# A fused attention and feed-forward kernel: one remainder modulo 512 bytes for all large buffers, a second gate/up block moved ahead, the last tile in two halves, and revised orders

## The chip, the cores and the metric

The kernel runs on one core of one Trainium2 chip. The time is the device time of one execution in microseconds; lower is better. PE is the tensor engine (PEld its weight loads), DVE the vector engine, ACT the scalar engine, POOL the GpSimd engine, and SP the engine that issues most of the DMAs.

## The reference

The input x is 2 x 512 x 512 in float32, a residual stream that passes four stages. In each, the last axis is normalized (mean off, divided by the root of the variance plus 1e-5) and the stage's result is added to x.

```
x = x + attention_a(ln(x))   # one head of 128: qkv = ln(x) @ Wqkv + b; softmax(q k^T / sqrt(128)) v @ Wo + bo
x = x + ffn(ln(x))           # gate, up: 512 -> 1376; inner = trunc(clip(silu(g) * u * 128, -128, 127))
                             # out = trunc(clip(inner @ w_down.T * 128, -128, 127))
x = x + attention_b(ln(x))   # 32 query heads, 8 key/value heads of 128, rotary embedding, causal,
                             # scores scaled by key ranges for later rows
x = x + ffn(ln(x))           # the same weights again
```

## The kernel before

x stays on the chip as eight tiles of 128 rows (NT = 8; four per batch). Each matrix operand is kept as two parts, hi (rounded to the fp32r type that PE takes) and lo (what is left), and a product is three matmuls: lo x hi, hi x lo, hi x hi (`product`, L1078 to L1080; `staged`, L1086 and L1089, does the same with the lo part awaited late). Layer norm of a tile: DVE's statistics (L834, L828, L830), POOL's power (L540), DVE's centering into xn_tmp (L840), four PE transposes (L1098), ACT's xn_hi (L646) and DVE's xn_lo (L846).

Weights come by DMA into six slots `raw`; ACT makes the hi part (L640), POOL the lo part (L533), and for the down weights DVE makes both (L915, L918). SP issues the loads in one order (`load`, `ffn`), each waiting until its slot has been consumed.

**Memory.** `sb` places the buffers one behind the other in each partition, rounded up to 32 bytes. In order: x, xn_hi, xn_lo, ident, raw; then stats, mv, vare, rstd, mhalf (192, 64, 32, 32 and 32 bytes); then xn_tmp, the tables, the gate/up weights wgu, the down weights wd, inner, and the f_ buffers. The buffers of the first attention (aw, aqk, av, a_p, apt, ao) and of the second (wq, wo, qT, k, pt, o, v, prob) lie over these, with a_bias (32 bytes) behind aw and a_nmax, a_sum, a_rec (32 bytes each) behind a_p. Every other buffer named here is a multiple of 512 bytes. Moving and stationary operands of a matmul in the profile's names: "bank<-xn_hi,wq_lo" moves xn_hi over the loaded wq_lo.

**Order of work.** The five engines run programs of their own, tied by semaphores. Each engine's order is a table written out by hand: PE_A, POOL_A, ACT_A and DVE_A for the first attention (and the norm and first gate/up blocks behind it), PE_FIRST and its like for the start of the second attention, PE_UNIT and its like for one unit of it. A unit is one key/value head for one batch: its q (L1078 to L1080 with wq), kv, transposed keys (kt), scores s(k, h), transposes of the probabilities t(k, kt) (L1314), the product with v, pv(k, kt), with pt_hi on ACT (L796) and pt_lo on DVE (L1043), and the output projection y(k) with wo. `walk` runs 8 groups of two units, 16 in all, each about 48 us. LAST_TURN ends it.

**Feed-forward.** There are NI = 11 chunks of 128 inner columns. For chunk i and batch b PE forms gate and up in banks 2b and 2b+1, 12 matmuls of 512 columns each (`gate_up`); ACT takes the Silu (L706), DVE the gated product f_z (L932); ACT's magnitude and sign (L698, L699), DVE's `truncate` (L898, L901, L906), POOL's product with the sign (L552) and DVE's `quantized` (L924) give inner. Then the down projection: per tile 22 matmuls of 512 columns (L1226, L1228), magnitude, truncate, sign product, DVE's add into x (L952), and in the last stage the store (L295). In the first feed-forward the first chunk's four blocks stand in PE_A: ("gu", b, t), t = 0 gate, t = 1 up. Block 0 of batch 0 precedes the transposes of tiles 4 to 7, the other three follow them.

## Time and profile before

| | us |
|---|---|
| median of 3 runs | 1199.08 (1199.05 to 1202.38) |
| the profiled execution, its own time | 1198.79 |
| its span | 1196.9 |
| PE busy | 1166.4 (97%), 6008 matmuls |
| DVE busy | 826.2 (69%) |
| ACT busy | 651.8 (54%) |
| POOL busy | 455.9 (38%) |
| chain that ended last, by engine | PE 90%, DVE 6% |

Each row of a timeline gives the start of an instruction and its duration. A matmul's duration (0.39 us for 512 columns) overlaps that of the next; how fast PE runs is read from the distance of starts. The granted clock is 1.00 for 2.4 GHz and 0.5 for 1.2 GHz.

By stage: first attention to 66 us, norm and first gate/up blocks to 76, feed-forward gate/up to 189 and down to 240, second attention to 1030, second feed-forward to the end (its down projection from 1146).

### The profile page before, as it was taken

The numbers are of one execution on the slowest core, as the hardware profiler recorded it, in microseconds if no ns is written. First come the engines' busy times: TensorE is split into PE (matmuls) and PEld (weight loads), VectorE is DVE, ScalarE is ACT, GpSimd is POOL, SyncE is SP. The second block draws the span as 40 slices with busy tenths as digits, with TensorE's granted clock in tenths as the row PEclk, the third lists the DMA queues.
The fourth block names the chain that finished last, engine by engine and source line by source line (L and its number), as shares of the span: only waits on it lengthen the run. The fifth ranks groups of instructions, "written<-read, shape, count | busy, mean of one in ns | idle before, by whom it ended". The sixth has DMA issues, their size and how long they took to land.

```text
span 1196.9 us, 19479 instructions
## 1 busy us (share of the span) xinstructions
PE 1166.4 (97%) x6008; PEld 969.4 (81%) x6008; DVE 826.2 (69%) x2056; ACT 651.8 (54%) x1491; POOL 455.9 (38%) x379
## 2 busy tenths in 40 slices
PE   7989999989999999999999999999999999999997
PEld 6668888777888888888888888888888877788886
DVE  6677666987666676676666766766668687667654
ACT  3634433337656666665765765766666667434421
POOL 5324442554433433422522532443343240344422
PEclk8999999999999999999999999999999999999999
DMA  5102111101101100100210110110110010022101
GB/s 188 46 27 80 53 61 44 45 10 45 36 10 36 45 10 22 53 13 0 61 26 0 53 35 0 41 37 9 35 44 9 19 45 1 27 80 79 35 18 53
DMA packets 24666, 45.76 MB, mean 38 GB/s; under 512 B 2864, under 2 KB 2864, under 8 KB 24624
## 3 DMA queue, kind: packets, MB, share of 16 engines
q1 hardware_dynamic: 23760, 43.92, 12.4%
q10 hardware_dynamic: 864, 1.31, 0.3%
q8 instruction: 23, 0.38, 0.1%
q14 instruction: 19, 0.16, 0.0%
HBM read 43.12 MB, written 2.10 MB: 38 GB/s over the span
## 4 chain that ended last, share of the span: by engine, by line
PE 90%; DVE 6%; issue 1%; POOL 1%; ACT 1%; DMA 0%; POOLq 0%; SPq 0%; DVEq 0%; ACTq 0%
PE bank L1078 18%; PE bank L1079 18%; PE bank L1080 18%; PE bank L1086 16%; PE bank L1089 9%; PE bank L1314 6%; PE bank L1228 2%; PE bank L1226 2%; DVE xn_tmp L840 1%; PE bank L1098 1%; PE bank L1290 1%; DVE stats L834 1%; DVE xn_lo L846 1%; POOL rstd L540 0%; DMA raw<-weights 0%
## 5 line engine op out<-in xcount | busy, mean ns | idle before, releaser
L597 POOL TENSOR_TENSOR rq_cos<-rq_cos,rq_sin 128x512 f32<-128x512 f32 x64 | 82.6, 1291 | 313.3 <-DVE rq_sin L1014 313.3
L787 ACT ACTIVATE prob<-prob,nmax 128x128 f32<-128x128 f32 (+3 forms) x256 | 142.8, 558 | 60.2 <-DVE nmax L1035 60.1
L1043 DVE TENSOR_TENSOR pt_lo<-bank,pt_hi 128x512 fp32r<-128x512 f32 x160 | 110.3, 689 | 61.9 <-ACT pt_hi L796 58.7
L739 ACT ACTIVATE prob<-prob,rec 128x128 f32<-128x128 f32 (+3 forms) x256 | 138.8, 554 | 20.7 <-DVE rec L1059 20.4
L796 ACT ACTIVATE pt_hi<-bank 128x512 fp32r<-128x512 f32 x160 | 94.6, 591 | 99.3 <-PE bank L1314 99.3
L552 POOL TENSOR_TENSOR f_val<-f_val,f_sgn 128x512 f32<-128x512 f32 x60 | 77.6, 1293 | 185.8 <-DVE f_val L906 185.8
L1078 PE MATMUL bank<-xn_hi,wgu_lo 128*128 128x512 f32 x352 | 140.3, 399 | 0.1
L1079 PE MATMUL bank<-xn_lo,wgu_hi 128*128 128x512 f32 x352 | 139.9, 398 | 0.0
L1080 PE MATMUL bank<-xn_hi,wgu_hi 128*128 128x512 f32 x352 | 139.8, 397 | 0.0
L1059 DVE RECIPROCAL rec<-esum 128x1 f32<-128x1 f32 x256 | 40.9, 160 | 98.0 <-ACT prob L787 51.5
L1078 PE MATMUL bank<-xn_hi,wq_lo 128*128 128x512 f32 x256 | 102.9, 402 | 1.9 <-DVE v_lo L991 1.9
L1035 DVE CUSTOM_DVE_ANT_0 prob<-bank,tab_m 128x256 f32<-128x256 f32 (+2 forms) x192 | 104.3, 543 | 0.0
L1080 PE MATMUL bank<-xn_hi,wq_hi 128*128 128x512 f32 x256 | 101.3, 396 | 0.0
L1079 PE MATMUL bank<-xn_lo,wq_hi 128*128 128x512 f32 x256 | 101.3, 396 | 0.0
L1086 PE MATMUL bank<-wo_lo,o_hi 128*128 128x512 f32 x256 | 100.3, 392 | 0.0
L1086 PE MATMUL bank<-wo_hi,o_hi 128*128 128x512 f32 x256 | 100.0, 391 | 0.0
L603 POOL TENSOR_TENSOR qT_lo<-rq_cos,qT_hi 128x512 fp32r<-128x512 f32 x64 | 82.9, 1296 | 34.6 <-ACT qT_hi L777 34.6
L1314 PE MATMUL bank<-ident,prob 128*128 128x128 f32 x640 | 93.4, 272 | 1.7 <-ACT prob L739 1.7
L1078 PE MATMUL bank<-k_hi,qT_lo 128*128 128x256 f32 (+2 forms) x256 | 89.5, 350 | 1.8 <-DVE k_lo L1003 1.1
L1314 PEld LDWEIGHTS bank<-ident,prob 128*128 128x128 f32 x640 | 77.1, 140 | 15.2 <-ACT prob L739 3.1
L698 ACT ACTIVATE f_abs<-f_z 128x512 f32<-128x512 f32 x44 | 27.8, 632 | 111.8 <-DVE f_z L932 111.8
L1080 PE MATMUL bank<-k_hi,qT_hi 128*128 128x256 f32 (+2 forms) x256 | 82.7, 323 | 0.0
(145 smaller groups left out, 3040.5 us busy)
## 6 DMA issues: line engine op xcount, KB each, us to landing
raw<-weights SPq DMA_DIRECT2D x149, 256.0 KB, 2.7
out<-x SPq DMA_DIRECT2D x8, 256.0 KB, 2.0
x<-x ACTq DMA_DIRECT2D x4, 256.0 KB, 5.7
x<-x SPq DMA_DIRECT2D x4, 256.0 KB, 5.5
tab_q<-rope_q SPq DMA_DIRECT2D x1, 512.0 KB, 4.0
tab_k<-rope_k SPq DMA_DIRECT2D x1, 512.0 KB, 5.1
tab_m<-masks SPq DMA_DIRECT2D x1, 384.0 KB, 6.0
raw<-weights ACTq DMA_DIRECT2D x1, 256.0 KB, 6.3
```

The lines of the kernel that those rows point to most:

```text
L603: pool.tensor_tensor(qT_lo[:, b, h, :], rq_cos[:, h % 2, :], qT_hi[:, b, h, :].bitcast(F32), ALU.subtract).then_inc(q_lo, 1)
L739: act.activation(prob[k % 2][:, h, 0:w], prob[k % 2][:, h, 0:w], ACT.Copy, scale=rec[:, k, h:h + 1]).then_inc(norm_done, 1)
L787: act.activation(prob[k % 2][:, h, 0:w], prob[k % 2][:, h, 0:w], ACT.Exp, bias=nmax[:, k, h:h + 1], scale=-1.0, accum_out=esum[:, k, h:h + ...
L796: act.activation(pt_hi[:, par, :], bank[5 + par][:], ACT.Copy).then_inc(pth_done, 1)
L1035: dve.tensor_tensor_reduce(p_out, src, causal[:, 512 - w:512], -SCALE, -LOWEST, ALU.add, ALU.min, nmax[:, k, h:h + 1]).then_inc(min_done, 1)
L1043: dve.tensor_tensor(pt_lo[:, par, :], bank[5 + par][:], pt_hi[:, par, :].bitcast(F32), ALU.subtract).then_inc(ptl_done, 1)
L1078: pe.matmul(out_ap, s_lo, m_hi, start=start and i == 0, stop=False)
L1079: pe.matmul(out_ap, s_hi, m_lo, start=False, stop=False)
L1080: r = pe.matmul(out_ap, s_hi, m_hi, start=False, stop=stop and i == n - 1)
L1086: pe.matmul(out_ap, a, b, start=start and i == 0, stop=False)
L1089: r = pe.matmul(out_ap, a, b, start=False, stop=stop and i == len(lo_terms) - 1)
L1314: r = pe.transpose(bank[5 + par][:, P * h:P * h + P], prob[k % 2][:, h, P * kt:P * kt + P], ident[:])
```

## The change

The small buffers stats and mv move ahead of x, and x then starts at a multiple of 128 bytes; vare, rstd and mhalf move behind the f_ buffers, a_bias, a_nmax, a_sum and a_rec to the end of their region. With that all large buffers have the same remainder modulo 512. The first feed-forward's second chunk of batch 0 (gate and up: ("gu", 0, 2) and ("gu", 0, 3)) moves into the first-stage tables, between the transposes of tiles 6 and 7 and behind them, before batch 1's first chunk; its Silu and gated product of chunk 0 get steps of their own, and the splits of its weights move to the tables of POOL and ACT. The last tile of the last down projection is computed in two halves of 256 columns in banks 6 and 7, each with its own magnitude, truncation, sign product (on DVE instead of POOL), add and store. All tables are reordered; the diff shows those parts of them that the text speaks of.

```diff
@@ -67,16 +67,14 @@
+        stats = sb("stats", [P, NT, 6])
+        mv = sb("mv", [P, NT, 2])
+        place[0] = -(-place[0] // P) * P
...
-        stats = sb("stats", [P, NT, 6])
-        mv = sb("mv", [P, NT, 2])
-        vare = sb("vare", [P, NT, 1])
-        rstd = sb("rstd", [P, NT, 1])
-        mhalf = sb("mhalf", [P, TB, 1])
...
@@ -99,12 +97,15 @@
+        vare = sb("vare", [P, NT, 1])
+        rstd = sb("rstd", [P, NT, 1])
+        mhalf = sb("mhalf", [P, TB, 1])
+        small_end = place[0]
...
-        a_bias = sb("a_bias", [P, 3])
...
@@ -112,14 +113,15 @@
-        a_nmax = sb("a_nmax", [P, NT])
-        a_sum = sb("a_sum", [P, NT])
-        a_rec = sb("a_rec", [P, NT])
...
+        a_bias = sb("a_bias", [P, 3])
+        a_nmax = sb("a_nmax", [P, NT])
+        a_sum = sb("a_sum", [P, NT])
+        a_rec = sb("a_rec", [P, NT])
...
@@ -290,10 +292,13 @@
-            for t in range(NT):
+            for t in range(NT - 1):
...
-            sp.wait_ge(stored, 16 * NT)
+            for half in range(2):
+                sp.wait_ge(f_res, 2 * NT + half)
+                sp.dma_start(out_t[:, NT - 1, C_HALF[half]], x[:, NT - 1, C_HALF[half]]).then_inc(stored, 16)
+            sp.wait_ge(stored, 16 * (NT + 1))
...
@@ -317,68 +322,67 @@
         PE_UNIT = [
-            ("s", 0, (0, 0)), ("kv", 1, 0), ("s", 0, (0, 1)), ("pv", -1, (2, 2)), ("kv", 1, 1),
-            ("t", -1, (3, 0)), ("s", 0, (0, 2)), ("kv", 1, 2), ("y", -1, 2), ("t", -1, (3, 1)),
-            ("pv", -1, (3, 0)), ("s", 0, (0, 3)), ("pv", -1, (3, 1)), ("t", -1, (3, 2)), ("kv", 1, 3),
-            ("ln", 0, ("t", 3, 0)), ("s", 0, (1, 0)), ("t", -1, (3, 3)), ("pv", -1, (3, 2)), ("q", 1, (0, 0)),
...
-            ("q", 1, (1, 0)), ("ln", 0, ("t", 3, 2)), ("kt", 1, 0), ("s", 0, (2, 1)), ("t", 0, (1, 0)),
-            ("t", 0, (1, 1)), ("q", 1, (1, 1)), ("q", 1, (2, 0)), ("s", 0, (2, 2)), ("s", 0, (2, 3)),
...
+            ("kv", 1, 0), ("s", 0, (0, 0)), ("s", 0, (0, 1)), ("pv", -1, (2, 2)), ("kv", 1, 1),
+            ("s", 0, (0, 2)), ("t", -1, (3, 0)), ("t", -1, (3, 1)), ("kv", 1, 2), ("y", -1, 2),
+            ("pv", -1, (3, 0)), ("t", -1, (3, 2)), ("s", 0, (0, 3)), ("pv", -1, (3, 1)), ("kv", 1, 3),
+            ("s", 0, (1, 0)), ("t", -1, (3, 3)), ("pv", -1, (3, 2)), ("q", 1, (0, 0)), ("s", 0, (1, 1)),
...
+            ("t", 0, (1, 0)), ("q", 1, (1, 1)), ("q", 1, (2, 0)), ("s", 0, (2, 2)), ("s", 0, (2, 3)),
+            ("t", 0, (1, 1)), ("ln", 0, ("t", 3, 3)), ("pv", 0, (1, 0)), ("q", 1, (2, 1)), ("pv", 0, (1, 1)),
...
         PE_FIRST = [
-            ("kv", 0, 0), ("q", 0, (0, 0)), ("ln", 0, ("t", 2, 5)), ("q", 0, (0, 1)), ("kv", 0, 1),
-            ("q", 0, (1, 0)), ("q", 0, (1, 1)), ("kv", 0, 2), ("ln", 0, ("t", 2, 6)), ("kv", 0, 3),
-            ("ln", 0, ("t", 2, 7)), ("q", 0, (2, 0)), ("q", 0, (2, 1)), ("q", 0, (3, 0)), ("kt", 0, 0),
-            ("q", 0, (3, 1)),
+            ("kv", 0, 0), ("q", 0, (0, 0)), ("ln", 0, ("t", 2, 5)), ("kv", 0, 1), ("q", 0, (0, 1)),
+            ("q", 0, (1, 0)), ("q", 0, (1, 1)), ("kv", 0, 2), ("ln", 0, ("t", 2, 6)), ("ln", 0, ("t", 2, 7)),
+            ("kv", 0, 3), ("q", 0, (2, 0)), ("q", 0, (2, 1)), ("kt", 0, 0), ("q", 0, (3, 0)), ("q", 0, (3, 1)),
...
@@ -387,12 +391,12 @@
         DVE_FIRST = [
-            ("q", 0, (0, 1)), ("ln", 0, ("a", 2, 7)), ("q", 0, (1, 1)), ("ln", 0, ("b", 2, 7)),
+            ("ln", 0, ("a", 2, 7)), ("q", 0, (0, 1)), ("ln", 0, ("b", 2, 7)), ("q", 0, (1, 1)),
...
@@ -465,55 +469,56 @@
         PE_A = [
...
-            ("y", 1, 1), ("y", 1, 2), ("y", 1, 3), ("gu", 0, 0), ("ln", 1, 4), ("ln", 1, 5), ("ln", 1, 6),
-            ("ln", 1, 7), ("gu", 0, 1), ("gu", 1, 0), ("gu", 1, 1),
+            ("y", 1, 1), ("y", 1, 2), ("y", 1, 3), ("gu", 0, 0), ("ln", 1, 4), ("gu", 0, 1), ("ln", 1, 5),
+            ("ln", 1, 6), ("gu", 0, 2), ("ln", 1, 7), ("gu", 0, 3), ("gu", 1, 0), ("gu", 1, 1),
...
         POOL_A = [
-            ("aw", 0, 1), ("pow", 0, 4), ("pow", 0, 5), ("aw", 0, 2), ("pow", 0, 6), ("pow", 0, 7),
-            ("bo", 0, 1), ("bo", 0, 2), ("bo", 0, 3), ("bo", 0, 4), ("aw", 0, 3), ("bo", 0, 5), ("bo", 0, 6),
-            ("bo", 0, 7), ("gu", 0, 0), ("pow", 1, 0), ("pow", 1, 1), ("pow", 1, 2), ("pow", 1, 3),
-            ("pow", 1, 4), ("pow", 1, 5), ("pow", 1, 6), ("pow", 1, 7),
+            ("aw", 0, 1), ("bo", 0, 1), ("pow", 0, 4), ("aw", 0, 2), ("pow", 0, 5), ("pow", 0, 6),
+            ("pow", 0, 7), ("aw", 0, 3), ("gu", 0, 0), ("bo", 0, 2), ("bo", 0, 3), ("bo", 0, 4), ("bo", 0, 5),
+            ("bo", 0, 6), ("bo", 0, 7), ("pow", 1, 0), ("pow", 1, 1), ("pow", 1, 2), ("gu", 0, 1),
+            ("pow", 1, 3), ("pow", 1, 4), ("pow", 1, 5), ("pow", 1, 6), ("pow", 1, 7),
...
@@ -559,7 +564,7 @@
-                    if not last:
+                    if not (last or n == 0 and isinstance(i, int) and i == 0):
...
@@ -615,7 +620,7 @@
-                    gu_lo(0, 0, 0)
+                    gu_lo(0, t, t)
...
@@ -661,7 +666,10 @@
-                    gu_hi(0, 0, 0)
+                    gu_hi(0, t, t)
+                elif what == "silu":
+                    act.wait_ge(f_gate, 1)
+                    silu(0)
...
@@ -691,21 +699,26 @@
+            def silu(b):
+                act.activation(f_sil[:, b, :], bank[2 * b][:], ACT.Silu, scale=1.0 / 128.0)\
+                   .then_inc(f_silu, 1)
+
...
-                        act.wait_ge(f_gate, done + b + 1)
-                        act.activation(f_sil[:, b, :], bank[2 * b][:], ACT.Silu, scale=1.0 / 128.0)\
-                           .then_inc(f_silu, 1)
-                        if b == 0 and not last:
+                        first = n == 0 and isinstance(i, int) and i == 0
+                        act.wait_ge(f_gate, done + b + (2 if first and b else 1))
+                        if not (first and b == 0):
+                            silu(b)
+                        if b == 0 and not last and not first:
...
@@ -804,6 +817,10 @@
+            act.wait_ge(f_sgd, f_steps + NB * NI + NT - 2)
+            for half in range(2):
+                act.wait_ge(f_y, 2 * NT + half)
+                magnitude(1, bank[6 + half][:, C_HALF[half]], 128.0, C_HALF[half])
...
@@ -884,27 +901,35 @@
+                elif what == "z":
+                    dve.wait_ge(f_silu, 1)
+                    dve.wait_ge(f_up, 1)
+                    gated(0)
...
+            def gated(b):
+                dve.tensor_tensor(f_z[:, b, :], bank[2 * b + 1][:], f_sil[:, b, :], ALU.mult)\
+                   .then_inc(f_zd, 1)
+
...
@@ -927,10 +952,11 @@
-                        dve.wait_ge(f_silu, done + 1)
-                        dve.wait_ge(f_up, done + 1)
-                        dve.tensor_tensor(f_z[:, b, :], bank[2 * b + 1][:], f_sil[:, b, :], ALU.mult)\
-                           .then_inc(f_zd, 1)
+                        first = n == 0 and isinstance(i, int) and i == 0
+                        if not (first and b == 0):
+                            dve.wait_ge(f_silu, done + 1)
+                            dve.wait_ge(f_up, done + (2 if first else 1))
+                            gated(b)
...
@@ -947,12 +973,20 @@
-                def add(t):
-                    dve.wait_ge(f_sgd, f_steps * n + NB * NI + t + 1)
-                    dve.scalar_tensor_tensor(out=x[:, t, :], in0=f_val[:, t % 2, :], scalar=127.0,
-                                             in1=x[:, t, :], op0=ALU.min, op1=ALU.add).then_inc(f_res, 1)
-
-                for t in range(NT):
+                def add(t, count=0, cols=slice(0, C)):
+                    dve.wait_ge(f_sgd, count or f_steps * n + NB * NI + t + 1)
+                    dve.scalar_tensor_tensor(out=x[:, t, cols], in0=f_val[:, t % 2, cols], scalar=127.0,
+                                             in1=x[:, t, cols], op0=ALU.min, op1=ALU.add).then_inc(f_res, 1)
+
+                def last_half(half):
+                    count = f_steps * 2 + half
+                    truncate(count, 1, C_HALF[half])
+                    dve.wait_ge(f_vald, count)
+                    dve.tensor_tensor(f_val[:, 1, C_HALF[half]], f_val[:, 1, C_HALF[half]],
+                                      f_sgn[:, 1, C_HALF[half]], ALU.mult).then_inc(f_sgd, 1)
+                    add(NT - 1, count, C_HALF[half])
+
+                for t in range(NT - n):
...
@@ -961,6 +995,9 @@
+                if n:
+                    last_half(0)
+                    last_half(1)
...
@@ -1170,10 +1207,14 @@
-                    pe.wait_ge(lo_done, lo_f[0] + 2)
-                    pe.wait_ge(ln_lo, NT + TB * (b + 1))
-                    pe.wait_ge(*(((a_ol, 1), (a_lo, 4)) if b == 0 else ((a_res, NT - 1), (a_ol, NB)))[t])
-                    gate_up(b, t, 0, 0, bank[2 * b + t][:], (f_gate, f_up)[t])
+                    i, j = divmod(t, 2)
+                    pe.wait_ge(lo_done, lo_f[0] + 2 * i + 2)
+                    if i == 0:
+                        pe.wait_ge(ln_lo, NT + TB * (b + 1))
+                        pe.wait_ge(*(((a_ol, 1), (a_lo, 4)) if b == 0 else ((a_res, NT - 1), (a_ol, NB)))[j])
+                    else:
+                        pe.wait_ge(f_zd, 1)
+                    gate_up(b, j, i, i, bank[2 * b + j][:], (f_gate, f_up)[j])
...
@@ -1190,6 +1231,8 @@
+                            if n == 0 and isinstance(i, int) and i == 1 and b == 0:
+                                continue
...
@@ -1217,17 +1260,19 @@
-                    for i in range(NI):
-                        if n == 0 and t > 2 and i == 4:
-                            norm(2, [t - 3])
-                        if t == 0 and i == NI - 1:
-                            pe.wait_ge(wd_done, NI * (n + 1))
-                            pe.wait_ge(f_qd, NB * NI * (n + 1) - 1)
-                        pe.matmul(bank[4 + t % 2][:], inner[:, i, b, q], wd_lo[:, i, :], start=i == 0,
-                                  stop=False)
-                        r = pe.matmul(bank[4 + t % 2][:], inner[:, i, b, q], wd_hi[:, i, :], start=False,
-                                      stop=i == NI - 1)
-                    r.then_inc(f_y, 1)
+                    whole = [(bank[4 + t % 2], slice(0, C))]
+                    halves = [(bank[6 + half], C_HALF[half]) for half in range(2)]
+                    for ps, cols in halves if n and t == NT - 1 else whole:
+                        for i in range(NI):
+                            if n == 0 and t > 2 and i == 4:
+                                norm(2, [t - 3])
+                            if t == 0 and i == NI - 1:
+                                pe.wait_ge(wd_done, NI * (n + 1))
+                                pe.wait_ge(f_qd, NB * NI * (n + 1) - 1)
+                            pe.matmul(ps[:, cols], inner[:, i, b, q], wd_lo[:, i, cols], start=i == 0, stop=False)
+                            r = pe.matmul(ps[:, cols], inner[:, i, b, q], wd_hi[:, i, cols], start=False,
+                                          stop=i == NI - 1)
+                        r.then_inc(f_y, 1)
```

## Rows read from the trace of the kernel before

**Rows 1.** The stretches view (start:end; us, busy us and count of PE, PEld, DVE, ACT, POOL; clock; DMA).
```profile
69.20:76.00 6.80, 4.63 (x22) 3.62 (x22) 5.20 (x13) 3.42 (x5) 1.86 (x3) 0.77 0.00 0
...
348.00:974.00 626.00, 625.98 (x3474) 532.53 (x3473) 429.16 (x1238) 395.53 (x976) 231.64 (x182) 1.00 0.10 27
```

**Rows 2.** Timeline of DVE in the first gate/up stage (start us, us, line, operation).
```profile
100.67 0.69 DVE L932 TENSOR_TENSOR f_z<-bank,f_sil 128x512 f32<-128x512 f32 x1 [2.29 <-PE bank L1080]
...
162.52 0.69 DVE L932 TENSOR_TENSOR f_z<-bank,f_sil 128x512 f32<-128x512 f32 x1 [0.81 <-PE bank L1080]
```

**Rows 3.** Timeline of ACT, last down projection.
```profile
1169.88 0.60 ACT L698 ACTIVATE f_abs<-bank 128x512 f32<-128x512 f32 x1 [3.90 <-PE bank L1228]
...
1189.82 0.60 ACT L698 ACTIVATE f_abs<-bank 128x512 f32<-128x512 f32 x1 [3.90 <-PE bank L1228]
```

**Rows 4.** Timeline of PE, one unit of the attention loop.
```profile
368.39 0.40 PE L1078 MATMUL bank<-xn_hi,wq_lo 128*128 128x512 f32 x1
...
369.80 0.28 PE L1078 MATMUL bank<-k_hi,qT_lo 128*128 128x256 f32 x1
...
370.85 0.40 PE L1086 MATMUL bank<-wo_lo,o_hi 128*128 128x512 f32 x1
...
371.54 0.39 PE L1086 MATMUL bank<-wo_hi,o_hi 128*128 128x512 f32 x1
...
372.67 1.07 PE L1089 MATMUL bank<-wo_hi,o_lo 128*128 128x512 f32 x4
```

**Rows 5.** Groups by line and form (count, busy us, mean ns, idle before them).
```profile
L1080 PE MATMUL bank<-xn_hi,wgu_hi 128*128 128x512 f32 x352 | 139.8, 397 | 0.0
...
L1080 PE MATMUL bank<-xn_hi,wq_hi 128*128 128x512 f32 x256 | 101.3, 396 | 0.0
```

**Rows 6.** Timeline of PE, scores of the first attention stage.
```profile
22.87 0.39 PE L1079 MATMUL bank<-aqk_lo,aqk_hi 128*128 128x512 f32 x1
...
24.02 0.40 PE L1078 MATMUL bank<-xn_hi,aw_lo 128*128 128x512 f32 x1
```

**Rows 7.** Timeline of PE between the first gate/up blocks.
```profile
69.18 0.63 PE L1098 MATMUL bank<-ident,xn_tmp 128*128 128x128 f32 x4
70.81 0.63 PE L1098 MATMUL bank<-ident,xn_tmp 128*128 128x128 f32 x4 [0.99 <-issue]
...
73.97 0.77 PE L1078 MATMUL bank<-xn_hi,wgu_lo 128*128 128x512 f32 x1
...
74.97 0.63 PE L1080 MATMUL bank<-xn_hi,wgu_hi 128*128 128x512 f32 x1
```

**Rows 8.** Table load of Silu, in the groups by line.
```profile
L706 ACT ACT_TABLE_LOAD x2 | 2.6, 1283 | 0.0
```

**Rows 9.** Timelines of PE and POOL around the first tile of the second norm.
```profile
49.95 2.54 POOL L533 TENSOR_TENSOR wgu_lo<-raw,wgu_hi 128x512 fp32r<-128x512 f32 x2 [4.11 <-ACT wgu_hi L640]
...
54.80 0.63 PE L1098 MATMUL bank<-ident,xn_tmp 128*128 128x128 f32 x4 [1.65 <-DVE xn_tmp L840]
```

**Rows 10.** Timelines of PE and DVE at the start of the attention loop's first unit.
```profile
252.49 1.59 DVE L840 TENSOR_SCALAR xn_tmp<-x,mv,rstd 128x512 f32<-128x512 f32 x1
...
254.14 0.65 PE L1098 MATMUL bank<-ident,xn_tmp 128*128 128x128 f32 x4 [1.85 <-DVE xn_tmp L840]
```

**Rows 11.** Timeline of PE, the same unit, a late pt_lo.
```profile
381.61 0.40 PE L1086 MATMUL bank<-pt_hi,v_hi 128*128 128x512 f32 x1
382.00 0.50 PE L1089 MATMUL bank<-pt_lo,v_hi 128*128 128x512 f32 x1
382.34 0.39 PE L1078 MATMUL bank<-xn_hi,wq_lo 128*128 128x512 f32 x1
```

**Rows 12.** Timelines of POOL and DVE behind the last matmul.
```profile
1192.41 1.26 POOL L552 TENSOR_TENSOR f_val<-f_val,f_sgn 128x512 f32<-128x512 f32 x1 [3.70 <-DVE f_val L906]
...
1193.71 0.69 DVE L952 SCALAR_TENSOR_TENSOR x<-f_val,x 128x512 f32<-128x512 f32 x1 [1.37 <-POOL f_val L552]
```

**Rows 13.** Groups by line and form: DVE on 256 columns.
```profile
L991 DVE TENSOR_TENSOR v_lo<-bank,v_hi 128x256 fp32r<-128x256 f32 x32 | 13.3, 415 | 0.0
```

More of the change, by code:

```diff
@@ L159, in build @@
         rk_sin = xn_tmp[:, 1, :].rearrange("p (t d) -> p t d", t=TB)
-        assert max(place[0], top) <= nc.sbuf_usable_end
+        assert place[0] <= top and small_end <= nc.sbuf_usable_end
         causal = tab_m[:, 0:512]
@@ L692, in run_a, with magnitude @@
                     act.activation(ao_hi[:, b, :], a_pv_bank(b)[:], ACT.Copy).then_inc(a_oh, 1)
+            def silu(b):
+                act.activation(f_sil[:, b, :], bank[2 * b][:], ACT.Silu, scale=1.0 / 128.0)\
+                   .then_inc(f_silu, 1)
             for step in ACT_A:
                 run_a(*step)
-            def magnitude(slot, src, scale):
-                act.activation(f_abs[:, slot, :], src, ACT.Abs, scale=scale).then_inc(f_absd, 1)
-                act.activation(f_sgn[:, slot, :], src, ACT.Sign).then_inc(f_sgnd, 1)
+            def magnitude(slot, src, scale, cols=slice(0, C)):
+                act.activation(f_abs[:, slot, cols], src, ACT.Abs, scale=scale).then_inc(f_absd, 1)
+                act.activation(f_sgn[:, slot, cols], src, ACT.Sign).then_inc(f_sgnd, 1)
             def ffn(n):
@@ L724, in ffn @@
                 chunk(NI - 1, 0, last=True)
-                for t in range(NT):
+                for t in range(NT - n):
                     act.wait_ge(f_sgd, f_steps * n + NB * NI + t - 1)
@@ L890, in run_a, with truncate @@
                     dve.tensor_tensor(x[:, j, :], a_y_bank(j)[:], x[:, j, :], ALU.add).then_inc(a_res, 1)
+            def gated(b):
+                dve.tensor_tensor(f_z[:, b, :], bank[2 * b + 1][:], f_sil[:, b, :], ALU.mult)\
+                   .then_inc(f_zd, 1)
             for step in DVE_A:
                 run_a(*step)
-            def truncate(count, slot):
+            def truncate(count, slot, cols=slice(0, C)):
                 dve.wait_ge(f_absd, count)
-                dve.tensor_scalar(f_rnd[:, slot, :], f_abs[:, slot, :], 128.0, ROUND, ALU.min, ALU.add)\
+                dve.tensor_scalar(f_rnd[:, slot, cols], f_abs[:, slot, cols], 128.0, ROUND, ALU.min, ALU.add)\
                    .then_inc(f_rndd, 1)
                 dve.wait_ge(f_rndd, count)
-                dve.scalar_tensor_tensor(out=f_off[:, slot, :], in0=f_rnd[:, slot, :], scalar=ROUND,
-                                         in1=f_abs[:, slot, :], op0=ALU.subtract, op1=ALU.is_gt)\
+                dve.scalar_tensor_tensor(out=f_off[:, slot, cols], in0=f_rnd[:, slot, cols], scalar=ROUND,
+                                         in1=f_abs[:, slot, cols], op0=ALU.subtract, op1=ALU.is_gt)\
                    .then_inc(f_offd, 1)
@@ L905, in truncate @@
                 dve.wait_ge(f_sgnd, count)
[L906 to L907 removed]
+                dve.scalar_tensor_tensor(out=f_val[:, slot, cols], in0=f_rnd[:, slot, cols], scalar=ROUND,
+                                         in1=f_off[:, slot, cols], op0=ALU.subtract, op1=ALU.subtract)\
                    .then_inc(f_vald, 1)
@@ L948, in ffn @@
                 quantized(NI - 1, 1)
-                def add(t):
-                    dve.wait_ge(f_sgd, f_steps * n + NB * NI + t + 1)
-                    dve.scalar_tensor_tensor(out=x[:, t, :], in0=f_val[:, t % 2, :], scalar=127.0,
-                                             in1=x[:, t, :], op0=ALU.min, op1=ALU.add).then_inc(f_res, 1)
-                for t in range(NT):
+                def add(t, count=0, cols=slice(0, C)):
[9 more added lines that the diff above has]
+                    add(NT - 1, count, C_HALF[half])
+                for t in range(NT - n):
                     truncate(f_steps * n + NB * NI + t + 1, t % 2)
```

34 lines of the change are left out of this document (15 added, 19 removed), and 94 rows, old and new, of tables (ACT_A, ACT_UNIT, DVE_A, DVE_UNIT).

## The prediction

> **What bounds the kernel now.** I read the stretches first, then the groups by line, then timelines of single stages. Between 348 and 974 us TensorE is busy 625.98 of 626 us at the full granted clock, while DVE has 429 [rows 1]. So the order of work and the other engines matter only where PE waits, and otherwise only the spacing of the matmuls does. The spacing isn't one number. In a gate/up stage the gated product is formed once per 24 matmuls of 512 columns; from 100.67 to 162.52 us there are eleven such intervals, 264 matmuls in 61.85 us: 234.3 ns each [rows 2]. In the last down projection the magnitude comes once per 22 matmuls of the same 512 columns; from 1169.88 to 1189.82 us there are four intervals: 19.94 / 88 = 226.6 ns each [rows 3]. Both clocks are full and both stages have idle room on the other engines. What differs is where the operands lie. inner and wd lie behind the 352 bytes of small buffers (stats to mhalf: 192 + 64 + 3 x 32), both with the same remainder modulo 512; xn lies ahead of them and wgu, wq, aw behind, so that each pair of moving and stationary operand is 352 bytes apart modulo 512. In the attention loop the same shows: six matmuls of xn and wq take 1.41 us (235 ns), while eight of wo and o, both behind the small buffers, take 1.82 us (227.5 ns); the first three of those eight take 0.69 (230) [rows 4]. A run needs some matmuls to settle.
>
> **The change, part by part.** Everything is summed against the profiled execution: 1198.79 us, its span 1196.9; the median of the runs is 1199.08, 0.3 above it.
>
> Alignment. All large buffers get one remainder. I take the pairs of xn and a weight down from 234.3 to 226.6, 7.7 ns each.
> - Gate/up: 352 x 3 = 1056 matmuls [rows 5] in long runs: 1056 x 7.7 ns = 8.1 us. In both stages PE is never idle, so all of it is on the path.
> - q: 256 x 3 = 768 [rows 5], in runs of 6 and 12 between matmuls of 256 columns and transposes. They settle as wo's run does, so 235 becomes 230.5: 768 x 4.5 = 3.5 us. Ends: 1.5 (never settled) and 6 (all settled).
> - The first attention stage has 72 of such matmuls in runs of 12: 0.4 us.
> - Runs that already match but start disturbed behind a q run (wo, pv, s): 0 to 2 us, taken 0.7.
> Sum 12.7, ends 9 and 16. The 256-column matmuls (kv) I leave at nothing: bounds plus and minus 1. Moving stats, a_bias and the rest costs no instruction.
>
> Is it the distance between the two operands, or where xn itself lies? The scores of the first stage read aqk against aqk, a matching pair that lies 32 bytes further (behind a_bias): five of them take 24.02 - 22.87 = 1.15 us, 230 ns [rows 6], like the first of wo's run and not like xn's. That speaks for the distance.
>
> The Trainium skill, in "TensorE: Matmul & The Clock Gate", section "Step-by-step: what each phase is for", says that the array reads its streaming operand and its next weights through two independent SBUF ports, so that a weight load takes nothing from the running matmul. By that rule addresses can't matter, and the alignment is worth zero; the same page ("Back-to-back issue gap") would put both stages at about 216 ns, an estimate by its formula. The rows stand 10 and 18 ns above it and differ from each other, so I go by the rows and keep the rule as a rival.
>
> Second gate/up block of batch 0. Before, PE goes from the transposes at 69.18 to the next gate/up at 73.97: 4.79 us for four tiles [rows 7]. Four tiles of four transposes need 4 x 0.44 = 1.76, from 0.63 for a group less the overlap of some 0.19; so 3.0 us are waits for the norm of batch 1. The clock then stands at 0.77 over the stretch [rows 1]; the next two matmuls take 1.00 us where 0.47 is due [rows 7], and with some five of them that is 1.0 us more. After, the up block of batch 0 (12 matmuls, 2.8 us) stands behind the first transposes, and the second gate block (2.8 us) between tile 6 and tile 7. The added wait is PE's for the gated product of block 0 (f_zd): behind it on PE stand the block, tile 7's transposes, the second up block and batch 1. Its chain is up block, then one DVE product of 0.69, while the two transposes take 0.88: at most 0.2 us is seen. On ACT the Silu now stands ahead of tile 5's xn_hi, with a table load of 1.28 us [rows 8]; DVE's xn_lo of tile 5 waits for that and then tile 7's transposes, which have 2.8 us of cover from the gate block; if that cover failed it would cost 1.9. On POOL the two wgu_lo of block 1 (2.54 us for such a pair [rows 9]) come ahead of the rstd of tile 3, PE having other transposes and products there. On SP the loads of block 1 keep their place behind the three tables; they wait for the slot of the fourth piece, which ACT and POOL now free earlier. Sum: 3.0 + 1.0 - 0.2 = 3.8, ends 2 and 4.2.
>
> First attention stage. The pair of wgu_lo at 49.95 to 52.5 holds POOL when the first rstd of the second norm is due, and PE waits 1.65 us for that tile [rows 9]. The new POOL order puts it ahead of the bias adds. 1.0 us; ends -1 and 3 for the whole revised stage, since a dip of the clock could go with the wait.
>
> Start of the attention loop. PE waits 1.85 us for xn_tmp of the last tile, whose centering starts at 252.49 behind two rope products on DVE [rows 10]. In the new order the statistics come ahead of the first of them and the centering ahead of the second, some 2 us sooner; PE also comes to the transposes sooner, by one kv block, so not all of it is gained. 1.5 with what kt gains by standing ahead of the last head; ends 0 and 3.
>
> Unit tables. Twice in each unit the third product of a pv finds pt_lo late. The longer one: 0.39 and 0.34 us where 0.23 stands each time, 0.27 lost [rows 11]; I put the other at 0.17 by the same pattern. New: transposes (3,1) stand 4 us before their pv, and (1,1) behind the scores, which puts pv(1,0) 0.44 later than its transposes allow. That would free 16 x 0.44 = 7.0; the faster q leaves DVE less time and other swaps may open a wait, so I take 4.0. Ends: -3 and 7.
>
> The last tile. Let the magnitude of tile 6 start at 0. Before: the last tile's starts at 4.98, the sign product at +2.59, the add at +3.89, its end at +4.58 [rows 3, 12]: 9.56. After: two half chains on slot 1. DVE is in order, so the first half waits for tile 6's add (4.58). A half is four two-input instructions of 256 columns, 0.415 [rows 13] plus 0.04 between them, and one tensor_scalar, taken at 0.33: 2.15. Two make 8.88. The sign product moves from POOL (1.26) to DVE. PE issues 44 matmuls of 256 columns for 22 of 512; at 2.4 GHz 512 columns are 213.3 ns of the 226.6, so each of the 22 more adds some 13.3 ns, 0.3 us in all, hidden by the DVE chain. Gain 0.65; ends 0.2 and 1. A ninth store of half the size costs nothing beyond that.
>
> Sum: 12.7 + 3.8 + 1.0 + 1.5 + 4.0 + 0.65 = 23.65. 1198.79 - 23.65 = 1175.1, with 0.3 for the median 1175.4.
>
> **Rivals.** (a) Alignment does nothing, and 234 against 227 comes from something else in the gate/up and q stages (which engine reads alongside, the bank written). For it: the skill's rule, and one transient that matches badly at 231 ns. Against it: wo's run lies between q runs in the same unit. Only the orders and the tail are left: 23.65 - 12.7 = 10.95, 1188.1. (b) The speed hangs on xn's own place, or on the remainder of all: then matching pairs (768 of wo, 352 of wd) can lose what xn gains, at 7.7 ns 8.6 us: 1198.8 + 8.6 - 10.95 = 1196.5. Rows 6 speak against it. (c) The slower one: the new PE table puts a pv or a score ahead of its data in each unit. A price for such a wait is the longest one above, 1.85 us [rows 10]. At 1.85 us x 16 = 29.6 in place of the gain of 4.0: 1175.4 + 33.6 = 1209. It decides from (1199.1 - 1175.4 + 4.0) / 16 = 1.7 us a unit. Against it: the wait of rows 11 is a sixth of that. (d) The orders bring only the gate/up filling: 1175.4 + 6.5 = 1182.
>
> **How the numbers follow.** My forecast (with d as its upper edge) 0.79, 1169 to 1183; (a) 0.12; (b) 0.06, half of it faster by over 0.3%, half within; (c) 0.03. The range 1168 to 1189 takes in (a) and the bounds of the parts. A change of 0.3% (3.6 us) is about what a measurement of this kernel can tell. Faster 0.94, same 0.03, slower 0.03.
>
> **What would show it.** Right: the gated products of a gate/up stage 24 x 226.7 = 5.44 us apart and not 5.62; q runs below 232; no PE wait of over 0.3 us among the transposes of tiles 4 to 7, and a clock of 1.00 there; 0.39 gone from the pv; the unit 0.5 to 0.8 us shorter; the last add 0.65 us sooner against the magnitude of tile 6. Wrong: an unchanged 234 (a), wd above 227 (b), a PE wait of over 1 us in every unit (c).

## The result, and the profile after

The changed kernel takes 1186.16 us (median of 4 runs, 1185.11 to 1187.56); the kernel before, run beside it, 1200.31 us. The ratio is 0.9887, with a 95% interval of 0.9874 to 0.9900: about 14 us less. The forecast said 1175.4 with a range up to 1189, so the sign and the range held, but 24 us were promised and 10 of them didn't come. The profiled execution took 1185.11 us, with a span of 1183.3.

To find where a difference lies, mark the same instructions in both traces (the first gate/up product, the first down product, the transposes of kt in each unit) and subtract. Times in us, from the two profiled executions:

| stretch | before | after | difference |
|---|---|---|---|
| start to the first gate/up product | 66.37 | 67.21 | +0.84 |
| gate/up 1 | 129.62 | 124.37 | -5.25 |
| down 1 | 43.95 | 43.90 | -0.05 |
| first kv product to kt of unit 0 | 18.90 | 17.93 | -0.97 |
| kt of unit 0 to 1, of 1 to 2 | 20.87, 47.96 | 21.93, 48.83 | +1.06, +0.87 |
| kt of unit 2 to kt of unit 15 | 623.53 | 619.38 | -4.15 |
| kt of unit 15 to gate/up 2 | 74.00 | 73.22 | -0.78 |
| gate/up 2 | 124.47 | 120.53 | -3.94 |
| down 2 and the end | 47.18 | 46.01 | -1.17 |

One mark has moved with the order: kt of unit 0 stands ahead of its last q block in the new order, six products or 1.4 us of work sooner. So the two rows on either side of it compare only as a sum, from the first kv product to kt of unit 1: 39.77 us before, 39.86 after.

The timeline of DVE in gate/up 2 of the kernel after (start us, us, operation):

```profile
1045.09 0.69 DVE L914 TENSOR_TENSOR f_z<-bank,f_sil 128x512 f32<-128x512 f32 x1 [1.31 <-PE bank L1117]
...
1137.57 0.69 DVE L914 TENSOR_TENSOR f_z<-bank,f_sil 128x512 f32<-128x512 f32 x1 [1.56 <-PE bank L1117]
```

Between these two lie 17 intervals of 24 products: 92.48 / 408 = 226.7 ns, where [rows 2] gave 234.3. The gated products are 5.44 us apart. That is the alignment, at full size.

The stretches view of after, for the same stretch as the first of [rows 1] (us, busy us and count of PE, PEld, DVE, ACT and POOL, clock, DMA), and the timeline of PE between the transposes:

```profile
69.20:76.00 6.80, 6.73 (x36) 5.33 (x35) 5.98 (x16) 3.56 (x5) 1.61 (x3) 1.00 0.00 0
```
```profile
73.24 1.03 PE L1135 MATMUL bank<-ident,xn_tmp 128*128 128x128 f32 x8
```

Here too the profile looks as forecast: PE is busy 6.73 of 6.80 us in place of 4.63, at a clock of 1.00 in place of 0.77, and the transposes of tiles 5 and 6 follow each other. But the group of the gate/up products (count, busy us, mean ns, idle time of PE just before them and what ended it), which waited 0.1 us in all before, now carries 2.0 us of it:

```profile
L1115 PE MATMUL bank<-xn_hi,wgu_lo 128*128 128x512 f32 x352 | 137.6, 391 | 2.0 <-DVE f_z L914 0.9 <-POOL wgu_lo L538 0.9
```

And the timeline shows where:

```profile
85.58 0.39 PE L1117 MATMUL bank<-xn_hi,wgu_hi 128*128 128x512 f32 x1
86.08 0.69 DVE L914 TENSOR_TENSOR f_z<-bank,f_sil 128x512 f32<-128x512 f32 x1 [4.09 <-PE bank L1117]
...
86.92 0.47 PE L1115 MATMUL bank<-xn_hi,wgu_lo 128*128 128x512 f32 x1 [0.94 <-DVE f_z L914]
...
91.93 1.46 POOL L538 TENSOR_TENSOR wgu_lo<-raw,wgu_hi 128x512 fp32r<-128x512 f32 x1
...
93.53 0.49 PE L1115 MATMUL bank<-xn_hi,wgu_lo 128*128 128x512 f32 x1 [0.89 <-POOL wgu_lo L538]
```

Call the gate and the up product of one chunk and batch, 24 products, a pair. Once both pairs of batch 0 are done early, two pairs of batch 1 stand in a row. They write the same two banks, so the second waits for the gated product of the first: 86.92 - 85.58 - 0.23 = 1.11 us. And chunk 2's weights overwrite chunk 0's, which batch 1's first pair reads; from its end to chunk 2's first product PE now has one pair of work and not two, and the split comes 1.05 us late (93.53 - 92.25 - 0.23). With 0.18 of slower passes behind them, 2.34 us.

### The profile page after: what moved, and what is told of

Same layout as the page of the kernel before. It is cut to its first block, busy times and chain, and to the rows that moved or that the text cites. A ratio compares the mean times of both kernels' runs of the same rounds, so it can differ in the third digit from the quotient of the medians.

```text
span 1183.3 us, 19535 instructions
## 1 busy us (share of the span) xinstructions
PE 1152.6 (97%) x6030; PEld 970.3 (82%) x6030; DVE 847.8 (72%) x2062; ACT 650.4 (55%) x1493; POOL 456.3 (39%) x378
## 4 chain that ended last, share of the span: by engine, by line
PE 89%; DVE 7%; POOL 1%; issue 1%; ACT 1%; DMA 0%; POOLq 0%; DVEq 0%; ACTq 0%
PE bank L1115 18%; PE bank L1117 17%; PE bank L1116 17%; PE bank L1123 16%; PE bank L1126 8%; PE bank L1359 6%; PE bank L1273 2%; PE bank L1272 2%; DVE xn_tmp L857 1%; PE bank L1135 1%; PE bank L1335 1%; DVE stats L851 1%; DVE xn_lo L863 1%; POOL rstd L545 1%; DVE f_off L926 0%
## 5 line engine op out<-in xcount | busy, mean ns | idle before, releaser
L1115 PE MATMUL bank<-xn_hi,wgu_lo 128*128 128x512 f32 x352 | 137.6, 391 | 2.0 <-DVE f_z L914 0.9
L1117 PE MATMUL bank<-xn_hi,wgu_hi 128*128 128x512 f32 x352 | 137.0, 389 | 0.0
L1116 PE MATMUL bank<-xn_lo,wgu_hi 128*128 128x512 f32 x352 | 137.0, 389 | 0.0
L1080 DVE TENSOR_TENSOR pt_lo<-bank,pt_hi 128x512 fp32r<-128x512 f32 x160 | 110.1, 689 | 17.8 <-ACT pt_hi L809 12.7
L1090 DVE TENSOR_TENSOR x<-bank,x 128x512 f32<-128x512 f32 x64 | 44.3, 691 | 63.3 <-PE bank L1126 62.7
```

What stands on the lines that cost most here:

```text
L1080: dve.tensor_tensor(pt_lo[:, par, :], bank[5 + par][:], pt_hi[:, par, :].bitcast(F32), ALU.subtract).then_inc(ptl_done, 1)
L1115: pe.matmul(out_ap, s_lo, m_hi, start=start and i == 0, stop=False)
L1116: pe.matmul(out_ap, s_hi, m_lo, start=False, stop=False)
L1117: r = pe.matmul(out_ap, s_hi, m_hi, start=False, stop=stop and i == n - 1)
```

## Experiments

Each difference between two traces below is taken between the same marks as in the table.

**1. The alignment alone, with xn where it was.** The kernel before; its small buffers go behind all others (the expectations below call this kernel dist0).

```diff
         raw = sb("raw", [P, RAW, C])
-        stats, mv, vare, rstd, mhalf = ...   (352 bytes)
         xn_tmp = sb("xn_tmp", [P, 2, C])
...
         top = place[0]
+        stats, mv, vare, rstd, mhalf = ...
```

> The kernel before with one edit: the five small buffers between raw and xn_tmp go behind all others (and the four small ones among those of the first attention stage behind their neighbours). xn keeps its own address; the weight tiles move 352 bytes, so xn and weight tiles are alike modulo 512. No order, table or tail of the change. Distance theory: the 512-column gate/up pass falls from 234.3 to 226.7 ns in 1056 products, the q pass from about 234.5 to 230.5 ns in 768; 8.1 + 3.1 + some 0.8 elsewhere gives 1188 us (1187 to 1190). Absolute-place theory (xn_hi and xn_lo themselves must lie at another remainder): xn has not moved, so 1200 us. Theory that the orders made the shorter pass possible: 1198 to 1200 us.

Measured: 1189.27 us, ratio 0.9913 (0.9898 to 0.9929), 10.6 us under the kernel before, run beside it (1199.85). Gate/up 2 falls from 124.47 to 120.53, units 2 to 14 from 623.53 to 621.30; two q products that follow each other start 231.6 ns apart there in place of 235.6 (mean from 348 to 940 us). xn hasn't moved, so its own place isn't the cause, and no table is needed for the shorter pass.

**2. The orders and the tail alone.** The changed kernel with the buffers of before.

> The changed kernel with the buffers placed as before: all orders, the moved gate/up block and the last tile in halves stay. Distance theory: every gate/up pass is back at 234.3 ns; gain left is gate/up fill 3.0 less its two new waits 2.3, last tile 1.2, attention start -1, first stage -0.8, unit tables 0 to 1: 1198 to 1199.5 us. If the orders carry the gain (each term as forecast, 3.8 + 1.0 + 1.5 + 4.0 + 0.65 = 11): 1189 us.

Measured: 1195.21 us, ratio 0.9967 (0.9956 to 0.9978), 4.6 us less, with gate/up 2 at 124.47 as before. Neither expectation was met: I had counted too little for the unit tables, which bring units 2 to 14 from 623.53 to 621.01 even without the alignment. 10.6 and 4.6 add up to 15.2, the change as a whole brought 14.

**3. How near must the remainders be?** The same layout as in 1, with some of the small buffers left between raw and xn_tmp: 32 bytes (vare), 128 (mv, vare, rstd), 256 (stats, mv). Then all of them ahead of x, which puts every tile at remainder 480 of 512, where only the weight tiles lay before.

> The kernel before with vare alone (32 bytes) between raw and xn_tmp, the other small buffers behind all: xn at the address of before, weight tiles 32 bytes further modulo 512. Theory that only equal remainders give the short pass: gate/up pass 230 to 238 ns, some 1198 to 1200 us. Theory that the pass grows with the distance: 227 to 228 ns, 1189 us.

> As dist32, with 128 bytes (mv, vare, rstd) between raw and xn_tmp: xn at remainder 128 of 512, weight tiles at 256. Theory A, that the two operands must have the same remainder modulo 512: gate/up pass 230 to 236 ns. Theory B, that each tile only has to begin at a multiple of 128 bytes (true of the kernel after and of dist0, of neither before nor dist32): 226.7 ns.

> As dist32, with 256 bytes (stats, mv) between: xn at remainder 128, weight tiles at 384. Theory A: 230 to 236 ns. Theory B: 226.7 ns. If the remainder modulo 256 were what counts, 226.7 ns here and more at 128.

> The kernel before with all five small buffers ahead of x: every tile at remainder 480 of 512, where the weight tiles of before lie, and xn 352 bytes further than before. Theory A (equal remainders, wherever): 226.7 ns and about 1188 us. Theory B (multiples of 128): 230 ns or more.

Timelines of DVE in gate/up 2, first 32 bytes, then 128, then 256, then all at 480:

```profile
1042.13 0.69 DVE L933 TENSOR_TENSOR f_z<-bank,f_sil 128x512 f32<-128x512 f32 x1 [1.20 <-PE bank L1081]
...
1137.33 0.69 DVE L933 TENSOR_TENSOR f_z<-bank,f_sil 128x512 f32<-128x512 f32 x1 [0.76 <-PE bank L1081]
```
```profile
1042.85 0.69 DVE L933 TENSOR_TENSOR f_z<-bank,f_sil 128x512 f32<-128x512 f32 x1 [1.15 <-PE bank L1081]
...
1137.66 0.69 DVE L933 TENSOR_TENSOR f_z<-bank,f_sil 128x512 f32<-128x512 f32 x1 [0.72 <-PE bank L1081]
```
```profile
1049.42 0.69 DVE L933 TENSOR_TENSOR f_z<-bank,f_sil 128x512 f32<-128x512 f32 x1 [1.31 <-PE bank L1081]
...
1131.02 0.69 DVE L933 TENSOR_TENSOR f_z<-bank,f_sil 128x512 f32<-128x512 f32 x1 [0.45 <-PE bank L1081]
```
```profile
1046.27 0.69 DVE L933 TENSOR_TENSOR f_z<-bank,f_sil 128x512 f32<-128x512 f32 x1 [1.31 <-PE bank L1081]
...
1127.87 0.69 DVE L933 TENSOR_TENSOR f_z<-bank,f_sil 128x512 f32<-128x512 f32 x1 [0.44 <-PE bank L1081]
```

17 intervals in 95.20 us, 17 in 94.81, 15 in 81.60 and 15 in 81.60:

| distance of weight tiles from xn, modulo 512 | remainders of xn, weights | ns per pass | us |
|---|---|---|---|
| 0 (experiment 1) | 128, 128 | 226.7 | 1189.27 |
| 0 (the changed kernel) | 384, 384 | 226.7 | 1186.16 |
| 0 (all at 480) | 480, 480 | 226.7 | 1187.53 |
| 256 | 128, 384 | 226.7 | 1190.75 |
| 128 | 128, 256 | 232.4 | 1197.64 |
| 32 | 128, 160 | 233.3 | 1197.31 |
| 352 (before) | 128, 480 | 234.3 | 1200.3 |

Two theories fall. Multiples of 128 don't suffice (the row of 128), and equal remainders modulo 512 are more than is needed (the row of 256). What all seven rows allow: the pass is short where the two operands of a product lie alike modulo 256 bytes, wherever that is, and 32 bytes off already cost nearly as much as 352. That is the simplest rule for the distances measured, not a proof of it: of the unlike ones only 32, 128 and 352 were tried. The times of 32, 128, 256 and 480 are of one execution each (the kernel before, run beside the last three, took 1198.71); the passes, not the times, carry the verdict.

**4. The unit and first-stage tables of the attention loop as before**, in the changed kernel.

> The changed kernel with the attention loop's walk as before (the four unit tables and the first-stage tables of that loop). Theory A, that the revised tables are worth nothing net (unit shorter by the q pass alone, start dearer by about 1 to 2 us of waits and half clock): 1184 to 1186 us, that is as after or up to 2 us faster. Theory B, that they bring what was forecast but something else hides it (16 x 0.25 + 1.5): 1190 to 1192 us.

Measured: 1189.50 us, ratio 0.9913 (0.9899 to 0.9927), just under the second theory by its time; its profiled span is 1185.0 against 1183.3. The marks say more. Units 2 to 14 take 621.21 against 619.38 and the last stretch 73.90 against 73.22, so the tables bring 2.5 us there; from the first kv product to kt of unit 1 they lose 0.2 (39.69 against 39.86), and from there to kt of unit 2 they lose 1.0 (47.83 against 48.83). Net 1.3 us in the traces. The medians stand 3.3 us apart; what makes up the other 2 isn't shown.

**5. Without the moved block.** The changed kernel with the first stage's walk of before.

> The changed kernel without the moved gate/up block: buffers, tables of the attention loop and the last tile as after; the first stage's walk as before. Theory: the move gains nothing, since the 2.67 us of waits among the transposes that it fills come back as 2.34 us of new waits (two blocks of batch 1 in a row) and 0.32 us that stay, and its walk leaves PE idle 1.41 us ahead of the first projection, behind which three of four traces show 7 to 12 passes of 426 ns. So 1184 to 1186 us, as after or up to 2 us faster; gate/up stage 124.3 us. Rival: the moved block is worth its 3 us: 1189 us.

Measured: 1185.30 us, ratio 0.9879 (0.9862 to 0.9895), no worse than after. The profiled execution is the longest of its four, 1187.99 us. Its timeline of PE shows what remains of the gaps:

```profile
73.10 0.63 PE L1117 MATMUL bank<-ident,xn_tmp 128*128 128x128 f32 x4 [1.00 <-issue]
74.43 0.83 PE L1117 MATMUL bank<-ident,xn_tmp 128*128 128x128 f32 x4 [0.70 <-DVE xn_tmp L848]
75.53 1.08 PE L1117 MATMUL bank<-ident,xn_tmp 128*128 128x128 f32 x4 [0.27 <-DVE xn_lo L854]
76.26 0.78 PE L1097 MATMUL bank<-xn_hi,wgu_lo 128*128 128x512 f32 x1
76.84 0.63 PE L1098 MATMUL bank<-xn_lo,wgu_hi 128*128 128x512 f32 x1
```

Gate/up 1 takes 125.55, that is 1.2 more than after, and all of the 1.2 is the half-clock stretch that these last rows show (a product every 0.42 us). Experiment 1 has the same three waits (1.16, 0.87, 0.64) and no such stretch; its gate/up 1 takes 124.33, after's 124.37. The four groups of transposes start equally far apart in both, to 0.01 us. So the waits filled and the waits made are of one size, and the move is worth only the stretch, where it occurs: in 4 of 7 traces with the old walk it did (before, this one, those at 256 and at 480).

**6. Half a block kept for later.**

```diff
-("ln", 1, 7), ("gu", 0, 3), ("gu", 1, 0), ("gu", 1, 1)
+("ln", 1, 7), ("gu_a", 0, 3), ("gu", 1, 0), ("gu", 1, 1), ("gu_b", 0, 3)   # 2 of 4 terms each
```

> The changed kernel, where the second half (two of four terms) of batch 0's second up block is computed behind batch 1's first block. Theory: the two new waits of PE at 85.6 and 92.2 us (1.11 and 1.05 us, with 0.18 of slower passes behind them) come from two blocks of batch 1 in a row in the same two banks, and from the weight split that gets one block's time in place of two; 1.36 us of work between the blocks covers both. Against it a wait of 0.2 to 0.4 us behind the last transposes. So 1.9 to 2.1 us less: 1184.1 us. Rival: VectorE or GpSimd is late by itself there and the waits move to a later block: 1186 us, as after.

Measured: 1185.17 us, ratio 0.9876 (0.9861 to 0.9891). Gate/up 1 takes 123.33: 1.04 less, half of what was expected. The same group of products, and the timeline of PE:

```profile
L1115 PE MATMUL bank<-xn_hi,wgu_lo 128*128 128x512 f32 x352 | 137.6, 391 | 1.0 <-POOL wgu_lo L538 0.8
```
```profile
94.97 0.49 PE L1115 MATMUL bank<-xn_hi,wgu_lo 128*128 128x512 f32 x1 [0.76 <-POOL wgu_lo L538]
```

The wait on the bank is gone and the wait on the weights stays. The half block was to have covered both. A split that was only short of time would have been covered; this one stands behind the rounding of batch 1 on ACT and POOL, which the next experiment puts to the test.

**7. The split brought ahead of that rounding**, on top of 6.

```diff
# ACT, first chunk
+    if first and b:
+        act.wait_ge(f_up, 2)
+        gu_hi(0, 2, 0)
# POOL, first chunk
+    if early and i == 0 and b:
+        gu_lo(0, 2, 0)
     signs(f_steps * n + NB * i + b + 1, b)
```

> The kernel with the deferred half block, and ScalarE and GpSimd split chunk 2's gate/up weights as soon as batch 1's first block has read chunk 0's, ahead of that block's rounding. Theory: the wait of 0.92 us that was left at 93.8 us is the weight split alone, queued behind the rounding on both engines; it goes, the other engines have room: gate/up stage 122.3 to 122.5 us (after 124.4), time 1184.0 us. Rival: the later rounding of batch 1 keeps its bank or its f_z late and a wait of 0.5 to 1.5 us appears at a later block: 1185 us or more.

Measured: 1182.80 us, ratio 0.9862 (0.9846 to 0.9879); gate/up 1 takes 122.45, 1.92 less than after. The median is 3.4 less, the span of the profiled execution 2.5. Beyond gate/up 1 the two traces differ in stretches at half clock: this one has none at the start of the attention loop, 1.4 us less, and a longer one in the first stage, 1.4 us more. Neither is the remedies' doing.

```profile
L1121 PE MATMUL bank<-xn_hi,wgu_lo 128*128 128x512 f32 x352 | 137.6, 391 | 0.2
```

The cause of both waits is shown: each went with its own remedy, and no wait of their size came back later.

**8. The warm-up transposes in their old places**, on top of 7.

> The same, with the warm-up transposes of the start in the order of before (four behind the fourth layer-norm tile, none ahead of the first). Theory: PE's wait ahead of the first projection is 0.5 to 0.9 us in place of 1.41 us, its clock stays full behind it, and the first attention stage (first projection to first gate/up product) takes 51.0 to 51.5 us in place of 51.4 to 53.6: 1182.5 us. Rival: the half-clock passes come from the arrival of x, not from the order: as mended within 0.5 us.

Measured: 1182.08 us, ratio 0.9860 (0.9844 to 0.9876). The first attention stage takes 51.44 us against 52.75 in 7. But the kernel after itself had 51.40 with the new order, and experiment 5 had 52.89 with the old one. Over all traces the stage takes 50.9 to 53.2 with the old walk and 51.4 to 53.6 with the new (8 and 9 aside). Two stretches at half clock decide it, each of which some traces have and others don't. One follows the first projection: 5 to 13 products 0.43 us apart, in four of the five traces with the new order of the warm-up transposes and in three of the nine with the old (9 counted). The other lies between 54 and 62 us, behind waits for the second norm, in all traces but those of 2, 7 and 9. With the second alone the stage takes 50.9 to 51.6, with the first alone 51.8 and 52.8, with both 52.6 to 53.6. Kernel 7 had the first, kernel 8 the second. So the order may matter for the first stretch; a gain of it isn't shown.

**9. The first score again ahead of the first kv block** in PE's unit table, on top of 8.

```diff
-("kv", 1, 0), ("s", 0, (0, 0)), ("s", 0, (0, 1)), ...
+("s", 0, (0, 0)), ("kv", 1, 0), ("s", 0, (0, 1)), ...
```

The reason stands in the timeline of after:

```profile
392.60 1.29 POOL L538 TENSOR_TENSOR wkv_lo<-raw,wkv_hi 128x512 fp32r<-128x512 f32 x1 [0.20 <-ACT wkv_hi L645]
...
393.60 0.40 PE L1126 MATMUL bank<-pt_lo,v_hi 128*128 128x512 f32 x1
...
394.05 0.38 PE L1115 MATMUL bank<-wkv_hi,xn_lo 128*128 128x256 f32 x1
```

The split of wkv ends at 393.89, and PE, which could have started at 393.83, starts at 394.05.

> The last mended kernel with one swap in PE's unit table: the first score again ahead of the first kv block, as before. Theory: the wait of 0.22 us and the slow pass of 0.10 us that the trace of after shows at the head of every second unit come from kv standing first, where GpSimd's split of the next wkv has just ended; 0.36 us of scores cover it, and units 2 to 14 take 1.9 us less (617.5 us in place of 619.4), the time 1180 us. Rival: the scores then wait for their own data, or the cover moves the wait to a later score: 619.4 us and 1182 us.

Measured: 1178.14 us, ratio 0.9826 (0.9812 to 0.9839). Units 2 to 14 take 617.54, 1.83 less, as expected. The other 1.1 us by which its span is shorter than that of 8 come ahead of the first kv product, from a first stage of 49.87 us. This trace has neither of the two half-clock stretches. The stretches view around the second one, of 8 and then of 9:

```profile
54.00:60.00 6.00, 4.97 (x22) 4.11 (x22) 4.30 (x8) 2.28 (x4) 3.12 (x3) 0.72 0.00 0
```
```profile
54.00:60.00 6.00, 4.30 (x28) 3.43 (x29) 5.52 (x14) 2.40 (x5) 3.86 (x4) 1.00 0.01 3
```

The swap can't have caused that: it stands far behind. Kernel 9 has the shortest time of all, 22 us under before and 8 under the change. Of the 7.2 us between its span and that of the change, 3.7 are the experiments' (1.9 in gate/up 1 and 1.8 in the units); 3.0 are the stretches at half clock that after has, in the first stage and in units 0 and 1, and this trace hasn't.

## Why the prediction was right in sign and 10 us too high in gain

By its own steps:

- **Alignment, 12.7 forecast.** Right in mechanism, mis-sized by 2. Gate/up 2 lost 3.94, gate/up 1 the same again, together 7.9 (forecast 8.1). The step called PE never idle in both stages; in gate/up 1 it waits among the transposes of [rows 7], which changes nothing in this term. The terms of the attention loop were too high: the q products come 4.0 ns sooner in experiment 1 and not 4.5, and units 2 to 14 gain 2.2, about 2.8 over 16 units by the same rate (forecast 3.5 for q and 0.7 for transients). Whole, 10.6. The sign given for it, q runs below 232 ns, is met in experiment 1 (231.6) and missed in the changed kernel (233.3). The distance theory held in the form that matters here, but the kernel asks for less than it gives: modulo 256 would do.
- **Second gate/up block, 3.8 forecast.** This step failed. The filling was right to the tenth (waits from 2.67 to 0.32 among the transposes, the clock back at 1.00). The step priced the wait for f_zd and each engine's queue up to batch 1's first pair, and stopped there. The pair that was taken out of chunk 1 had been the cover between two pairs of batch 1, for its banks and for chunk 2's weights; 2.34 us came back there. What is left is 1.3 us, the half-clock stretch that the trace of before has there; without it (experiment 1) nothing is left.
- **First attention stage, 1.0 forecast.** This step failed too: it named the wrong engine for the wait. The new POOL order does what it was to do, rstd follows vare at once and is ready at 52.13, and PE waits for that tile 1.65 us as before. The centering starts at 54.39, because DVE has it behind a probability split, a tile's statistics and an add of its own; before, with POOL late, it started at 54.00. Against the first projection that is 38.6 us in place of 38.9, so 0.3 is what the earlier rstd gave:

```profile
51.58 0.55 POOL L545 TENSOR_TENSOR rstd<-vare,mhalf 128x1 f32<-128x1 f32 x1 [5.71 <-DVE vare L847]
...
54.39 1.00 DVE L857 TENSOR_SCALAR xn_tmp<-x,mv,rstd 128x512 f32<-128x512 f32 x2
...
55.19 0.63 PE L1135 MATMUL bank<-ident,xn_tmp 128*128 128x128 f32 x4 [1.65 <-DVE xn_tmp L857]
```

  From the first projection to the first gate/up product 51.28 became 51.40. In addition the first projection came 0.71 later (15.10, then 15.81); it varies between 15.0 and 16.2 over the traces, with both walks.
- **Start of the attention loop, 1.5 forecast.** This failed too. The centering does come 2.1 us sooner against the first kv product. But the wait on xn_tmp of the last tile only falls from 1.85 to 1.24 us, as PE comes sooner as well, and kt, which had not waited, now waits 1.03 for its own xn_tmp from POOL:

```profile
247.54 0.66 PE L1135 MATMUL bank<-ident,xn_tmp 128*128 128x128 f32 x4 [1.24 <-DVE xn_tmp L857]
...
253.41 0.66 PE L1335 MATMUL bank<-ident,xn_tmp 128*128 128x128 f32 x4 [1.03 <-POOL xn_tmp L597]
```

  PE's waits up to kt of unit 1 add up to 5.2 us where they were 5.5. And behind the last of them, 1.89 us as before, it runs at half clock for 3.4 us. The stretches of after, and the end of that wait:

```profile
268.00:273.30 5.30, 3.51 (x20) 2.82 (x18) 4.67 (x14) 2.96 (x8) 1.16 (x1) 1.00 0.00 0
273.30:277.70 4.40, 4.31 (x16) 3.71 (x17) 2.17 (x11) 2.69 (x9) 1.35 (x2) 0.61 0.00 0
```
```profile
273.39 0.47 PE L1115 MATMUL bank<-xn_hi,wq_lo 128*128 128x512 f32 x1 [1.89 <-DVE v_lo L1028]
...
274.48 0.63 PE L1116 MATMUL bank<-xn_lo,wq_hi 128*128 128x512 f32 x1
```

  Kernel 8, with the same tables but for the warm-up and the half block, has no such stretch. From the first kv product to kt of unit 2 it takes 87.2 us, the old tables 87.5 (experiment 4), after 88.7. So the order is worth 0.3 us, and the stretch cost 1.5.
- **Unit tables, 4.0 forecast.** Mis-sized: 2.5 in experiment 4. The waits on pt_lo of [rows 11] went: of their 26 places in units 2 to 14 one is left, at 0.06 us. Those 26 had cost 5.9 us (3.06 ahead of the late product and 2.86 behind it), 0.45 a unit, so the 0.44 of the step was right; but the tables shortened these units by 1.83 only. About 4 us came back in them. 1.83 of that is the first line of the new PE table, kv ahead of the score, which meets the split of wkv in every second unit: experiment 9 took it away and had that much back. What takes the rest no run shows. The step had taken 3.0 us off its 7.0 for such waits, over all units, and that was too little.
- **Last tile, 0.65 forecast.** Came out larger, 1.17. From tile 6's magnitude to the last add's end it takes 8.67 in place of 9.56 (forecast 8.88): the timeline of after has the start of the one and the start of the other,

```profile
1172.46 0.60 ACT L710 ACTIVATE f_abs<-bank 128x512 f32<-128x512 f32 x1 [3.90 <-PE bank L1273]
...
1180.71 0.42 DVE L978 SCALAR_TENSOR_TENSOR x<-f_val,x 128x256 f32<-128x256 f32 x1
```

  and the span ends 2.17 us behind the add where it was 2.45 before. The last store is half as large, which would account for it; no run separates the two. The step had put the store at nothing.

The measured terms, 10.5 for the alignment, 1.3, -0.8, -1.2, 2.5 and 1.2, add up to 13.5 of the 13.6 us between the two spans. So three of the six steps failed, the moved block, the first stage and the start of the loop: together 6.3 us were forecast and -0.7 came.

The rival that the alignment is worth nothing is out by experiment 1. It rested on the Trainium skill, "TensorE: Matmul & The Clock Gate", section "Step-by-step: what each phase is for", on two independent ports for the streaming operand and the next weights. This case's runs measure otherwise, and the measurement decides: with the same instructions and the same orders, 226.7 and 234.3 ns by the addresses alone. Where in the chip the two reads meet, no run here shows. The rival that xn's own place decides is out by experiment 1 and by the kernel at 480, the rival of a wait in every unit by the table of stages. The last one, that the orders bring only the gate/up filling, is out as it stands: that filling brings 1.3, the unit tables 2.5.

## What to carry to other kernels

Ask of a block that is moved to fill a gap what it covered where it stood, for banks as well as for buffers, and follow that up to the next use of each. Compare the spacing of equal matmuls between stages whose operands lie differently; small buffers between large ones cost 3% of such a pass here, and putting them last cost nothing. Put the consumer of freshly split weights not first in a repeated block, but behind work that is ready. Before moving work on one engine to make a result come sooner, look where the next engine has its use of that result in its own order. And look at the granted clock of both traces before a difference of 1 or 2 us is given to a change.
